# A post-norm block on one Trainium2 core: the last pair's two batches run as units of their own, with a shorter warm-up and a new order of the instructions

### What does this kernel compute?

```python
x = layernorm(x + attn0(x))   # 16 heads of 8: q, k rms-normed and rotated,
                              # pattern = (q k^T / 8)^2 * causal, z = pattern v, x + z Wo^T
x = layernorm(x + ffn0(x))    # blockwise FP4 quantize-dequantize of x, of h and of the weights,
                              # h = silu(xq Wg^T) * (xq Wu^T), then hq Wd^T (352 wide)
x = layernorm(x + attn1(x))   # g = gelu(x K^T), 512 keys; g / |g| * sqrt(512) @ V
x = layernorm(x + ffn1(x))    # gelu(x W1 + b1) W2 + b2, 512 wide
```

### What does the change do?

Three things change. First, from output_projection on, pair 7 no longer runs as one: unit 7 is its first batch, unit 8 its second, each with half the columns, in all stages, norms, quantizations and stores. Everything before output_projection stays by pairs, and z_scaled(7) serves both units. A wait for the unit before (`u - 1`) becomes `before(u)`: units 7 and 8 both wait for unit 6 where they write different halves of one buffer; waits by `u % 2` stay, so unit 8 shares the buffers of unit 6. Second, keep_warm issues 9 matmuls, not 22. Third, the lists of all four engines, the table of banks and PSUM_TURNS are written anew. The diff, cut to its core (the same edit repeats in the other stages; of the lists the stretches at the start, around qx_out(3) and transpose_xq(3), and at the end):

```diff
+LAST = PAIRS - 1
+UNITS = PAIRS + B - 1
...
+def batches(u):
+    return range(B) if u < LAST else range(u - LAST, u - LAST + 1)
+def before(u):
+    return u - 1 if u <= LAST else u - 2
+def own(u, width):
+    b = batches(u)
+    return slice(b[0] * width, (b[-1] + 1) * width)
...
-            for u in range(PAIRS):
+            for u in range(UNITS):
                 sp.wait_ge(s["ln4_out"], u + 1)
-                sp.dma_start(out[u, :, :], x4[u % 2][:, :]).then_inc(stored[u % 2], 16)
+                sp.dma_start(out[min(u, LAST), :, own(u, P)], x4[u % 2][:, own(u, P)]).then_inc(stored[u % 2], 16)
...
-            keep_warm(22)
+            keep_warm(9)
...
                 for n in range(NC):
-                    mm = pe.matmul(at("key_scores", u, 2)[:, n // 2, n % 2 * T:(n % 2 + 1) * T],
-                                   keys[:, n * P:(n + 1) * P], x2_t[u % 2][:, :], start=True, stop=True)
+                    mm = pe.matmul(at("key_scores", u, 2)[:, n // 2, n % 2 * T:(n % 2 + 1) * T][:, own(u, P)],
+                                   keys[:, n * P:(n + 1) * P], x2_t[u % 2][:, own(u, P)], start=True, stop=True)
...
-                dve.tensor_tensor(x4[u % 2][:, :], at("ffn_down", u)[:, 0:T], x3_b2[:, :], ALU.add).then_inc(s["ln4_in"], 1)
+                cols = own(u, P)
+                dve.tensor_tensor(x4[u % 2][:, cols], at("ffn_down", u)[:, cols], x3_b2[:, cols], ALU.add).then_inc(s["ln4_in"], 1)
```

More of the change, by code:

```diff
@@ L42 @@
 BANK = {
[L43 to L67, removed]
+    "project": (1, 4, 6, 1, 1, 2, 1, 1),
+    "transpose_qk": (6, 3, 6, 1, 1, 5, 4, 5),
+    "scores0": (2, 2, 2, 1, 1, 4, 3, 4),
+    "transpose_last": (4, 4, 5, 2, 7, 6, 3, 3),
+    "transpose_rq": (4, 3, 6, 3, 2, 3, 6, 4),
+    "scores1": (4, 2, 2, 3, 3, 1, 4, 2),
+    "turn_state": (6, 3, 4, 4, 7, 1, 6),
+    "z_state": (7, 7, 7, 7, 1, 1, 7, 3),
+    "output_projection": (1, 1, 4, 7, 1, 3, 4, 4, 6),
+    "transpose_feats": (4, 4, 6, 1, 5, 1, 2, 4),
+    "turn_gate_up": (6,),
+    "transpose_xq": (1, 1, 3, 7, 2, 7, 7, 4, 5),
+    "gate": (6, 1, 6, 2, 2, 6, 1, 4, 4),
+    "up": (2, 3, 2, 4, 5, 1, 6, 5, 4),
+    "turn_down": (7,),
+    "transpose_h": (5, 4, 6, 5, 1, 3, 2, 4, 5),
+    "mlp_down": (7, 4, 5, 4, 1, 3, 3, 6, 6),
+    "transpose_x2": (3, 5, 6, 2, 1, 2, 2, 1, 1),
+    "key_scores": (4, 5, 1, 5, 6, 1, 2, 4, 2),
+    "sum_squares": (7, 7, 3, 5, 7, 7, 2, 4, 6),
+    "weigh_values": (3, 1, 4, 3, 7, 1, 1, 5, 6),
+    "mean_squares": (1, 7, 7, 5, 4, 6, 7, 2, 7),
+    "transpose_x3": (1, 4, 5, 1, 7, 3, 7, 3, 1),
+    "ffn_up": (6, 6, 5, 5, 6, 4, 4, 3, 1),
+    "ffn_down": (1, 2, 7, 3, 3, 7, 7, 5, 6),
 }
@@ L70 @@
          "key_scores": 2, "ffn_up": 2, "turn_gate_up": 2}
[L71 to L106, removed]
@@ L671, in _ @@
             mlp_down(0)
+            transpose_qk(5)
             scores0(4)
             z_state(3)
+            z_pattern(3)
+            scores1(4)
+            project(6)
+            add_state(4)
             transpose_last(4)
-            scores1(4)
-            z_pattern(3)
-            transpose_rq(4)
+            turn_state(3)
+            transpose_feats(4)
+            transpose_x2(0)
+            project(7)
             output_projection(3)
-            transpose_x2(0)
+            transpose_xq(2)
@@ L693, in _ @@
+            z_state(4)
+            transpose_rq(5)
+            z_pattern(4)
             transpose_x2(1)
-            add_state(4)
+            transpose_qk(6)
+            transpose_xq(3)
             key_scores(1)
-            project(7)
-            transpose_qk(6)
-            z_state(4)
-            transpose_xq(3)
-            z_pattern(4)
+            gate(3)
+            output_projection(4)
+            turn_state(4)
+            up(3)
             transpose_x3(0)
             transpose_h(2)
-            scores0(5)
@@ L728, in _ @@
-            output_projection(5)
+            gate(4)
             mlp_down(3)
             turn_state(5)
-            gate(4)
-            sum_squares(2)
-            up(4)
-            add_state(6)
-            transpose_feats(6)
-            transpose_rq(6)
-            transpose_x2(3)
+            up(4)
+            ffn_down(0)
+            turn_state(6)
+            scores1(7)
+            z_state(6)
+            transpose_rq(6)
+            z_pattern(6)
+            transpose_x2(3)
+            transpose_rq(7)
@@ L738, in _ @@
+            sum_squares(2)
+            key_scores(3)
+            output_projection(6)
+            transpose_h(4)
             mean_squares(2)
```

1279 lines of the change are left out of this document (696 added, 583 removed).

### What did one profiled run look like?

One profiled execution on the slowest core, in us unless ns is written; L12 is line 12 of the kernel. 1 busy time (PEld: TensorE's weight loads), 2 busy tenths in 40 slices (PEclk: granted clock), 3 DMA queues, 4 the chain that ended last, 5 costly groups with the idle time before them and its releaser, 6 DMA issues.

```text
span 226.8 us, 5511 instructions
## 1 busy us (share of the span) xinstructions
PE 204.1 (90%) x1905; PEld 154.5 (68%) x1905; DVE 190.0 (84%) x516; ACT 133.8 (59%) x257; POOL 86.4 (38%) x124
## 2 busy tenths in 40 slices
PE   8945978898899799899999999999999999999980
PEld 8713455475657476777677869667897978888780
DVE  0299999999998999999889978997899998554444
ACT  0089579759784778377693774864353475343620
POOL 5003442309208319321633573065544033445251
PEclk9999699999999999999999999999999999999998
DMA  6920010010001000000000000000010000010001
GB/s 203 356 88 0 4 31 20 0 49 0 3 1 46 3 26 0 0 6 0 4 0 3 0 3 1 3 0 4 13 36 1 0 3 0 0 49 0 25 27 46
DMA packets 6075, 5.99 MB, mean 26 GB/s; under 512 B 1440, under 2 KB 5408, under 8 KB 6048
## 3 DMA queue, kind: packets, MB, share of 16 engines
q1 hardware_dynamic: 5184, 4.99, 6.9%
q10 hardware_dynamic: 864, 0.65, 0.9%
HBM read 4.58 MB, written 1.05 MB: 25 GB/s over the span
## 4 chain that ended last, share of the span: by engine, by line
PE 52%; issue 20%; DVE 16%; POOL 6%; ACT 3%; POOLq 0%; DVEq 0%; ACTq 0%
PE psum L326 9%; PE psum L415 7%; PE psum L557 4%; PE psum L339 3%; PE psum L456 3%; PE psum L603 3%; PE psum L366 3%; PE psum L332 3%; POOL ln_rstd L2014 3%; PE psum L511 2%; PE psum L521 2%; ACT pat L819 2%; POOL ln_veps L2009 2%; DVE x L1320 2%; PE psum L434 1%
## 5 line engine op out<-in xcount | busy, mean ns | idle before, releaser
L2046 POOL TENSOR_SCALAR_AFFINE_SELECT pat<-pat 128x1024 f32<-128x1024 f32 x32 | 40.1, 1272 | 56.7 <-ACT pat L819 56.7
L819 ACT ACTIVATE pat<-psum 128x1024 f32<-128x1024 f32 x32 | 31.6, 1029 | 13.8 <-PE psum L415 13.5
L2009 POOL TENSOR_TENSOR ln_veps<-ln_mv,ln_eps 128x2 f32<-128x2 f32 x32 | 9.4, 296 | 59.4 <-DVE ln_mv L1314 59.4
L2014 POOL TENSOR_TENSOR ln_rstd<-ln_veps,minus_half 128x2 f32<-128x2 f32 x32 | 23.4, 736 | 1.6
L415 PE MATMUL psum<-q_wide,k_t 32*128 32x512 f32 x128 | 18.4, 642 | 4.9 <-DVE v_raw L1341 1.8
L1320 DVE TENSOR_SCALAR x<-y,ln_mv,ln_rstd 128x128 f32<-128x128 f32 x48 | 16.8, 393 | 5.2 <-POOL ln_rstd L2014 5.2
L819 ACT ACTIVATE h<-psum,b_sb 128x256 f32<-128x256 f32 x32 | 12.5, 476 | 10.3 <-PE psum L603 10.3
L326 PE MATMUL psum<-values,g 128*128 128x128 f32 x128 | 16.0, 278 | 0.7 <-DVE h L1489 0.7
L456 PEld LDWEIGHTS psum<-pat,v_wide 128*32 128x32 f32 x512 | 13.5, 110 | 4.5 <-issue 4.5
L326 PE MATMUL psum<-w_sb,h 128*128 128x128 f32 x128 | 15.8, 277 | 0.6 <-DVE x L1570 0.6
L326 PEld LDWEIGHTS psum<-values,g 128*128 128x128 f32 x128 | 15.1, 192 | 1.9 <-issue 1.8
(11 more groups left out here) (130 smaller groups left out, 484.9 us busy)
## 6 DMA issues: line engine op xcount, KB each, us to landing
xt_in<-in_x_t SPq DMA_DIRECT2D x8, 128.0 KB, 3.8
x_in<-in_x SPq DMA_DIRECT2D x8, 128.0 KB, 3.0
out_dram<-x SPq DMA_DIRECT2D x8, 128.0 KB, 1.7
w_sb<-in_w SPq DMA_DIRECT2D x2, 256.0 KB, 3.9
gu_raw<-in_w_gu ACTq DMA_DIRECT2D x1, 384.0 KB, 3.9
keys<-in_keys_t SPq DMA_DIRECT2D x1, 256.0 KB, 4.0
values<-in_vals SPq DMA_DIRECT2D x1, 256.0 KB, 4.8
wqkv<-in_w_qkv_t SPq DMA_DIRECT2D x1, 192.0 KB, 4.1
```

The lines of the kernel that those rows point to most:

```text
L819: return nc.scalar.activation(dst, src, func, **kw)
L2009: pool.tensor_tensor(ln.veps[:, :], ln.mv[:, :, 1], ln_eps[:, :], ALU.add).then_inc(s[ln.name + "_veps"], 1)
L2014: pool.tensor_tensor(ln.rstd[:, :], ln.veps[:, :], minus_half[:, :], ALU.pow)\
L2046: pool.affine_select(out=part, in_=part, compare_op=ALU.is_ge, fill=0.0, base=0, pattern=[[0, 2 * HG], [1, P]], channel_multiplier=-1).the ...
```

### How long did it take before?

| What | us |
|---|---|
| Median of 3 runs | 228.06 (227.95 to 228.82) |
| The profiled execution | 228.6 |
| Its span, first to last instruction | 226.8 |
| TensorE busy | 204.1 (90%) |
| VectorE busy | 190.0 (84%) |
| ScalarE busy | 133.8 (59%) |
| GpSimd busy | 86.4 (38%) |

### What happened to the run time?

The edit saved 3.2% of the run time.

The changed kernel took 221.05 us (median of 3 runs, 220.80 to 221.35) where the kernel before took 228.06: a ratio of 0.968, interval 0.965 to 0.972, 7.0 us less. The ratios of the experiments leave out executions that lay far above the others of their kernel (491.17 us of after_again, 229.26 and 333.88 of before_warm9, 245.17 of the kernel before), while the medians are of all.

A forecast was written before the change was run, and what follows sets the result against it. VectorE was taken to pace the first half, TensorE the second. TensorE's end at 217.4 plus 5.3 of tail gave a 222.7 us span, 4.1 less than before; from the median 228.06 that is 224.0, range 221.5 to 226.3.

The forecast's parts named there:

- The head: Kernel start: with fewer dummy matmuls and qgu_amax ahead of bias_qk(0), VectorE's list begins 2.72 us earlier.
- The order: New lists at the handover: transpose_xq(3) at 97.8 instead of 101.41, with 1.5 us less TensorE work behind it.
- The second count: The same count at qh_out(2): transpose_h(2) at 101.5, TensorE's rest 113.9 us, its end at 215.4.
- rival (a): Order gives nothing beyond the head, as VectorE might wait for TensorE: 225.4 to 226.8 us; chance outside forecast range 0.11.
- The split: Pair 7 as units 7 and 8 from output projection: 0.85 us more TensorE work, bounds 0.3 and 1.3.
- The tail: After the last matmul: 5.3 us, taken as unchanged, 0.6 saved against a new wait; bounds -0.6 and +0.8.
- the store wait: Near the end, ln4_in(8) waits until unit 6's store has landed: 0.3 to 0.8 us.
- The two regimes: VectorE paces the first half (busy 88.4 of 90 us), TensorE the second (89.5 of 90).
- (c): Slower: TensorE stays at the lower clock in the head and becomes the bound there, costing 3.8 us or more; chance 0.11.
- The sum: Whole span: TensorE's end at 217.4 plus 5.3 gives 222.7 us against 226.8, 4.1 less.
- the choice among the counts: Last matmul's end counted at three handovers as 217.3, 215.4 and 217.8; 217.4 taken, between the two late ones.

The follow-up runs named there:

- after_again: The changed kernel as it is, run again beside the other experiments: 220.94 us, ratio 0.964 to the kernel before.
- before_warm9: The kernel before with 9 first matmuls instead of 22 and nothing else: 227.21 us, ratio 0.986 to the kernel before.
- no_split: The changed kernel with pair 7 kept whole, its new order and 9 first matmuls staying: 226.62 us, ratio 0.989 to the kernel before.
- x4_free: The changed kernel with unit 8's result in the free half of unit 7's output tile, so ln4_in(8) waits for no store: 220.51 us.
- the four additions: Four runs of the changed kernel with about 2 us added on TensorE (early 222.97, late 222.32 us) or on VectorE (early 223.55, late 221.90 us).
- warm_fill: The changed kernel with 23 more matmuls, their results unread, in three early gaps of TensorE: 223.13 us, ratio 0.973 to the kernel before.

### Why was the prediction wrong, point by point?

- **The head** held. bias_qk(0) at 8.02 (8.37 forecast; the rope tables were ready 0.2 sooner), hidden first projection, qgu_amax in its place. That the first projection would run slow and be covered was right too: 2.39 us, done at 7.50. The nine matmuls took 4.2 us, not 3.2 to 3.8, since the price per record was a mean over slow and quick ones; the cover hid that as well. What the warm-up is worth in the end depends on where the half-clock stretch falls, which the forecast of a fixed 2.7 did not have.
- **The order** held as a count: transpose_xq(3) at 97.54 (97.8 forecast), work behind it 0.7 less (0.65 forecast: 1.5 less by the order, 0.85 more by the split). The second count missed: transpose_h(2) was due at 101.5 and came at 102.92. As a cause it failed: behind transpose_xq(3) the new order without the split was counted at 118.6 us and took 122.3 in no_split, and by itself it is worth nothing beyond the warm-up. That is rival (a)'s number, not its mechanism: VectorE did not come to wait in the first half, the loss stands at the end.
- **The split is the step that failed.** I priced it as a cost, 0.3 to 1.3 us of TensorE's work, and took TensorE's rest from the trace of before with its waits as they stood, "TensorE hardly pauses". The work fits (0.8 by the measure above, 1.5 with the quartile; 0.85 taken), but the rest held 6.8 us of waits by the same measure, many short, and the split is what makes them fewer: 5.9 us in this order, 2.1 net against the old one. That term stood in the sum at zero, and no bound of mine went below zero there. Without any measure: the split was to add 0.85 us to the rest and took 5.1 off it. That the rest as a whole was missed by only 2.2 (119.5 forecast, 117.3 measured) is luck, since the 3.7 us that the order cost more than counted stand against it.
- **The tail** was sized at nothing and gave 0.8. Both halves of the argument were there: the store wait came and costs 0.42 (x4_free), inside the 0.3 to 0.8 forecast; but the saving was 1.2, not 0.6. Stats 0.49 to 0.29 and scaling 0.60 to 0.35 by the earlier trace rows; the add (0.42 to 0.29), its aggregate (0.25 to 0.18), GpSimd's root (0.69 to 0.54) and the store behind the last scaling (2.2 to 1.9) bring the rest.
- **The two regimes** were a reading of busy shares that the four additions refute. The sum by one handover still worked, because it carries one list's lateness and the other's remaining time; but "it lies beside TensorE's work, at no cost" was not tested by the profile. Time added on VectorE after the handover arrives. The earlier trace rows spoke against the regimes already: qx_out(3) ended at 99.8 and transpose_xq(3) started only at 101.41, because TensorE was still in z_state(4) until 101.49. In the changed kernel it starts 0.05 us behind it. So the 3.9 us there are 2.35 of VectorE, as forecast (2.3), and the rest is TensorE's own lateness.
- **Rivals.** (c), a clock that makes the kernel slower, did not come: its two stretches last about 3 us each. Its mechanism is nevertheless the largest unsteady term here, 1 to 2.5 us whenever z_pattern meets it while VectorE is due.
- **The sum.** 222.7 was forecast for the span, 219.3 came: 0.3 at the handover, 2.2 behind it (2.1 of it waits by the measure above), 0.1 by the choice among the counts, 0.8 of tail.

What stays open: how much the old order would gain from the split without being planned anew, and what an order planned for a whole last pair would give. Neither was tried; the old order gives unit 8 no place before unit 6 has freed the buffers that it shares.

### What carries over to other kernels?

Before pricing a split at the end of a pipeline, add up the waits of the engine that ends last over its whole remaining stretch, not the long ones alone: when the last unit has nothing to run beside it, halving it can return several times the instructions that it costs. Busy shares say which engine is fuller, not which has room: two microseconds put on either engine arrived at the end in the traces of all four places, so an edit is free only if a row shows what waits behind it and for how long. And when a gain at the start is missing at the end, look for the instruction at which the two traces' shift changes: here that was one z_pattern at half clock or one VectorE instruction beside a select, each in a single row.

### What did the runs show of the hardware?

- The lower clock comes in stretches of 3 to 7 us, one to three in a run: 14 to 17 and 28 to 31 us in the changed kernel; in warm_fill, with fills in the gaps, one from 21 to 28.
- An addition, product or scaling of VectorE with all its tensors in SBUF can wait for a running GpSimd select to end, up to 0.90 us; seven such rows in the first 200 us of the changed kernel, 4.8 us together (0.27 to 0.90 each), none with selects of 0.3 us.
- GpSimd's power on one column took 0.54 to 0.55 us, on two columns 0.69 to 0.70 (at the end of the changed kernel and of the kernel before).
